# Equal keys summed among 128 edges instead of 256, one scatter in flight instead of two

### What is the reference?

```
edge_index = jnp.stack([src, dst])
x = x + attention(relu(layernorm(x)), edge_index)        # segment_sum by src
x = x + gated(relu(layernorm(x)), edge_index, attr_4)    # messages, segment_sum by dst
x = x + feedforward(relu(layernorm(x)), edge_index, attr_64)  # messages, segment_sum by dst
x = x + convolution(relu(layernorm(x)), edge_index)      # segment_sum(xs[col], row)
```

### What was edited?

SET goes from 2 to 1. The matrix of equal keys and the sums are then over 128 edges, a set is one block, and so every scatter waits for the one before it. Between two scatters stand the gathers of one block: two in the attention and message stages, one in the convolution.

```diff
 HEAD = 6
-SET = 2
+SET = 1
 ZEROS = 4
```

### What did one profiled run look like?

One profiled execution on the slowest core, in us unless ns is written; L12 is line 12 of the kernel. 1 busy time (PEld: TensorE's weight loads), 2 busy tenths in 40 slices (PEclk: granted clock), 3 DMA queues, 4 the chain that ended last, 5 costly groups with the idle time before them and its releaser, 6 DMA issues. The chain is left out here.

```text
span 5675.6 us, 70401 instructions
## 1 busy us (share of the span) xinstructions
PE 3041.4 (54%) x13524; PEld 2066.9 (36%) x13524; DVE 2962.3 (52%) x12405; ACT 2758.6 (49%) x6914; POOL 3974.4 (70%) x3434
## 2 busy tenths in 40 slices
PE   1222221002555544999987888886888884222256
PEld 0111111001333333444444455443555553222245
DVE  3444444995333332888883333333999994010056
ACT  4555554993111111777763333334777773111168
POOL 4777775886777775777776888885555555777722
PEclk8555555555676666999998999998999997555589
DMA  7334334664343343333323444443222222333378
GB/s 260 87 88 88 88 88 95 223 224 127 89 89 86 87 90 70 106 110 112 107 87 102 95 96 93 93 94 74 96 96 98 98 98 57 60 59 60 56 245 308
DMA packets 390642, 621.81 MB, mean 110 GB/s; under 512 B 90280, under 2 KB 193900, under 8 KB 388912
## 3 DMA queue, kind: packets, MB, share of 16 engines
q0 software_dynamic: 188160, 247.73, 20.5%
q1 hardware_dynamic: 195096, 339.60, 18.8%
q10 hardware_dynamic: 7320, 33.78, 1.5%
HBM read 361.02 MB, written 259.84 MB: 109 GB/s over the span
## 5 line engine op out<-in xcount | busy, mean ns | idle before, releaser
L249 POOL DMA_INDIRECT agg<-msg_out,msg_target x392 | 629.0, 1605 | 158.1 <-issue 114.6
L225 PE MATMUL att_sums<-att_val,att_same 128*128 128x130 f32 x784 | 184.1, 428 | 750.2 <-ACT att_val L419 397.1
L225 PE MATMUL msg_p_sum<-msg_msg,msg_same 128*128 128x128 f32 x1568 | 294.3, 364 | 455.4 <-DVE msg_msg L743 455.3
L269 POOL DMA_INDIRECT msg_x_src<-x,msg_idx x392 | 399.3, 1019 | 149.3 <-issue 118.3
L269 POOL DMA_INDIRECT msg_x_dst<-x,msg_idx x392 | 387.6, 989 | 119.5 <-issue 118.9
L225 PEld LDWEIGHTS msg_p_sum<-msg_msg,msg_same 128*128 128x128 f32 x1568 | 271.3, 269 | 534.6 <-DVE msg_msg L743 275.4
L225 PEld LDWEIGHTS att_sums<-att_val,att_same 128*128 128x128 f32 x784 | 171.5, 331 | 762.5 <-issue 762.5
L225 PE MATMUL conv_sums<-conv_val,conv_same 128*128 128x128 f32 x784 | 181.4, 425 | 472.1 <-ACT conv_val L1507 235.8
L1426 PE MATMUL ff_p_o<-fw,ff_hid 128*128 128x128 f32 x2352 | 344.6, 314 | 124.2 <-DVE ff_hid L1338 124.2
L1338 DVE SCALAR_TENSOR_TENSOR ff_hid<-ff_pre 128x512 f32<-128x512 f32 x294 | 396.8, 1403 | 0.1
L1426 PEld LDWEIGHTS ff_p_o<-fw,ff_hid 128*128 128x128 f32 x2352 | 326.3, 225 | 146.9 <-DVE ff_hid L1338 104.7
(11 more groups left out here) (184 smaller groups left out, 10818.8 us busy)
## 6 DMA issues: line engine op xcount, KB each, us to landing
agg<-zero SPq DMA_DIRECT2D x147, 512.0 KB, 4.5
x<-gru_x POOLq DMA_DIRECT2D x98, 264.0 KB, 2.5
ff_x<-x SPq DMA_DIRECT2D x98, 264.0 KB, 2.7
x<-ff_x POOLq DMA_DIRECT2D x98, 262.0 KB, 2.5
nconv_x<-x SPq DMA_DIRECT2D x98, 262.0 KB, 4.8
natt_agg<-agg SPq DMA_DIRECT2D x98, 260.0 KB, 2.8
x<-natt_x POOLq DMA_DIRECT2D x98, 260.0 KB, 2.8
gru_x<-x SPq DMA_DIRECT2D x98, 260.0 KB, 2.7
```

The lines of the kernel that those rows point to most:

```text
L225: product = nc.tensor.matmul(sums[:, j, 0:columns], K.same[:, s, i, (j - first) * P:(j - first + 1) * P], rows[:, s, i, :], start=(i == fi ...
L249: pool.indirect_dma_start(table[:, :], bass.IndirectOffsetOnAxis(ap=K.target[:, s, j:j + 1], axis=0), out[:, s, j, :], None, compute_op=AL ...
L269: pool.indirect_dma_start(rows[:, s, j, :], None, source[:, :], bass.IndirectOffsetOnAxis(ap=K.idx[:, s, at + j:at + j + 1], axis=0)).then ...
```

### How fast was the old version?

| | before |
|---|---|
| median of 3 runs | 5686.26 us (5678.77 to 5691.72) |
| span of the profiled execution | 5675.6 us |
| GpSimd (POOL) busy | 3974.4 us, 70% |
| TensorE (PE) busy | 3041.4 us, 54% |
| VectorE (DVE) busy | 2962.3 us, 52% |
| ScalarE (ACT) busy | 2758.6 us, 49% |
| scatters (L249) | 392 + 196 + 196, about 1.6 us each on GpSimd |
| a scatter's issue to its landing | 3.2 / 3.4 / 5.7 us (least, median, most) |

### What was expected?

GpSimd's issue of gathers and scatters sets the pace, and what counts is each scatter's wait for the one before. 5686 + 150 + 65 + 40 + 40 gave about 5980 us, between 5890 and 6060; slower 0.95.

### Did it help?

The edit cost 7.4% of the run time.

The changed kernel takes 6099.72 us (median of 4 runs, 6096.61 to 6108.53) against 5682.52 us for the kernel before in the same comparison: 1.0741 times as long, 95% interval 1.0724 to 1.0759. That is +417 us.

What follows compares the result with a forecast made beforehand.

Steps and rivals of the forecast that it cites:

- the price of the loads beside a scatter: Where the index row loads beside a scatter, a restart of 5.1 us passes 4.5 us once a group: perhaps +40 us.
- longer gathers: First gathers after a scatter are longer, now twice as often: 0.07 us x 588, about +40 us.
- the wait of every scatter for the landing of the one before: In the edge stages, a restart comes about 4.1 us after the start of the scatter it waits for.
- The convolution's wait: Convolution: 3.2 us of work under a 4.1 us restart, so the wait shows every time; 46 groups, about +150 us.
- Two gathers hide the landing: Attention and two message stages: a scatter, two gathers and three issues take 4.5 us, so the landing stays just hidden.
- The tails: Stage ends without gathers: a pair takes 5.95 us, two lone scatters 8.1; +2.2 us per pair, +65 us in all.
- nobody waits for them: Edge stages: TensorE and VectorE are idle for much of them, so halving sums and comparisons relieves engines nobody waits for.

### Why the prediction missed

The prediction was +294 us, to 5980 us, at most 6060; the kernel lost 417 us and takes 6099.72. The direction and two of its four terms held. The step that failed is the price of the loads beside a scatter, which was too low by a factor of five; a smaller term, for longer gathers, did not exist.

The main cause, as forecast, is the wait of every scatter for the landing of the one before. Serial scatters with the old sums over 256 edges took 6173.61 us, about 488 us more than the kernel before; the lighter sums over 128 gave 71 us of it back. A restart below is the time from one scatter's start to the next one's.

- **The convolution's wait, forecast at +150 us: held.** One gather leaves 3.2 us of GpSimd's work under a restart of about 4.1 us. With the group's index-row load cut from 256 KB to 2 KB, so that hardly anything else stood beside the scatters, the steady part of that stage (up to the last scatter that has gathers behind it) took 759.1 us against 609.6 us before the change, +150 us. And a second, useless gather for every block, about 250 us of GpSimd's work, left the whole time at 6103.63 us: ordinary restarts went from 4.2 to 4.5 us, and the long ones beside the loads were gone.
- **Two gathers hide the landing in the attention and message stages: held, away from the loads.** Three of four restarts take about 4.5 us there, which is GpSimd's own work. With the clears taken out, and in the second stage the index rows too, the steady parts of the two message stages took 806.3 and 820.2 us, against 800.7 and 817.4 before the change.
- **The tails, the ends of the stages without gathers, forecast at +65 us: held.** Added over the four stages they went from 165.0 to 231.8 us, +67 us. (A pair takes 5.91 us by the forecast's own lines, not the 5.95 it wrote; the term stays as it is.)
- **Longer gathers after more frequent changes between scatter and gather, forecast at +40 us: not there.** The first gather behind two scatters took 1.02 us, behind one scatter it takes about 0.98; GpSimd's busy time went from 3974.4 to 3955.2 us. The step read the longer gather behind two scatters as the price of every change. Its sum also counted all 588 changes of three stages, though 294 of them were there before.
- **The loads beside a scatter, forecast at +40 us: mis-sized, some 210 us.** Once a group SyncE loads the next index row (256 KB) and, in three of the stages, clears a part of the next table (512 KB). The forecast took the one restart with a load beside it in the old convolution, 5.1 us, and let it pass 4.5 us once a group in the attention and message stages; 0.6 us in some 45 groups of three stages is 81 us by its own numbers, not 40. But that restart stood behind the second scatter of a pair, with the load issued at that scatter's very start. In the changed kernel a restart with loads beside it takes 5.3 to 5.8 us in those stages. The forecast also gave the convolution no such term, where every fourth restart takes 5.5 us instead of 4.2. Taking clears or rows away gave 33, 48 and 73 us in the two message stages and the convolution; attention was left as it is in that run, and there 44 long restarts of 5.78 against 4.47 us come to 58 us, an estimate. Together about 212 us, and with +150 and +67 this is the 429 us by which the edge stages grew (two rests of 8 us, one up in the steady parts and one down ahead of the tails, cancel). The rest of the execution was about 10 us shorter.

What a load does there, the DMA view of the changed kernel's attention stage shows, first from a scatter's start to the next with no load moving beside it (503.98 to 508.45), then from 508.45 to 514.40. q0 is GpSimd's queue, q1 SyncE's:

```profile
DMA packets 208, 0.20 MB, mean 44 GB/s; under 512 B 48, under 2 KB 176, under 8 KB 208
...
q0 software_dynamic: 208, 0.20, 29.8%
```

```profile
DMA packets 672, 1.05 MB, mean 177 GB/s; under 512 B 240, under 2 KB 368, under 8 KB 672
...
q1 hardware_dynamic: 432, 0.79, 39.9%
q0 software_dynamic: 240, 0.26, 23.3%
```

In the second stretch 0.79 MB of loads and clears move beside the scatter and its gathers, and the scatter lands 5.1 us after its start instead of 3.5. Its 128 packets of 520 B start 2.2 to 3.1 us after the scatter's start in the first stretch, and 2.9 to 4.7 us after it in the second, among the packets of the row and the clear, which start up to 4.2 us after it. Over the convolution a scatter lands 3.4 us after its issue in the median and 5.3 at most. The Trainium skill (DMA: Bandwidth & Descriptors, Queues, rings and completion order) says that each DMA engine takes the queues it has work for in turn, a packet at a time. The trace agrees so far as it goes: from 511.25 to 513.20 us it has 172 packets of q0 and 100 of q1, and a packet of the scatter took no longer than without loads (80 against 100 ns on average). The same page of the Trainium skill (Why a DMA increments its semaphore by 16 and not by 1) adds that a DMA counts as landed only when all of its engines have finished; no run here shows the engines one by one.

That the lighter sums were worth 71 us beside one scatter in flight was not in the forecast either, which held that nobody waits for them. GpSimd does not, but in the attention and first message stages VectorE's end of a group is what lets SyncE issue the next loads. With sums over 128 the row is issued 0.33 us ahead of a scatter's start in attention (median), with sums over 256 0.26 us behind one, and the long restart there goes from 5.78 to 6.41 us. Issuing the loads later with the sums over 128 kept, by cutting the index load ahead of them into pieces, took 6206.33 us, more than the sums over 256 did. In the first message stage of these two kernels, groups with the row at the same place (0.85 to 1.2 us behind a scatter's start) had the same restart, 5.92 and 5.91 us, so there it is the place and not the work. In two stages without loads the smaller sums made no clear difference: the second message stage took 820.2 us with them and 815.0 without, the convolution 759.1 and 770.4, in one run each.

### What carries over to other kernels?

Where a serial chain of DMAs sets the pace, compare the time from one DMA's start to the next one's earliest start (here 4.1 us) with the issuing engine's own work in between (4.5 us with two gathers, 3.2 with one). The chain here that hid its landing by a few tenths of a microsecond lost that beside most of the loads that shared the DMA engines with it: list what other queues issue in each period, and price a meeting from a run in which it happens, not from an order that had slack. An engine off the path may still decide when those other transfers start, as VectorE did here.

### What did the runs show of the hardware that was not expected?

The same loads cost more or less by where they begin against the scatter. A 256 KB row issued about 1.3 us ahead of a scatter's start, with no clear behind it, cost nothing in the first message stage (restart 4.47 us); about 1.05 us behind, it made 4.2 us into 5.5 in the convolution; about 2.1 us behind, with two gathers, it cost nothing again (4.47). With the 512 KB clear following the row, the restart was 5.3 us with the row 1.3 us ahead, 5.8 with it 0.33 us ahead, 6.4 with it 0.26 us behind, 6.9 to 7.0 with it 0.5 to 0.85 us behind, and 5.9 again with it 0.85 to 1.2 us behind. Why the dearest place lies there stays open.
